# A fused attention and MLP block: three changes of order in the pairs of slots

### What does this kernel compute?

```python
x_tok = transpose(x.reshape(B, C, H * W), (0, 2, 1))
res = layernorm(x_tok, norm_w, norm_b)
q, k, v = (einsum('bsc,hcd->bshd', res, W) + b for W, b in ((Q_W, Q_b), (K_W, K_b), (V_W, V_b)))   # 8 heads of 32
attn = softmax(einsum('bshd,bthd->bhst', q, k) / sqrt(C), axis=-1)
o = einsum('bshd,hdc->bsc', einsum('bhst,bthd->bshd', attn, v), O_W) + O_b + x_tok
m = layernorm(o, ln2_w, ln2_b)
out = gelu(m @ W1.T + b1) @ W2.T + b2 + o          # exact gelu; back to B, C, H, W
```

### Which lines change?

Three things are moved, and nothing is added or removed. On GpSimd, the subtraction for the second half of `z_lo` is done ahead of the addition of slot 13 instead of slot 14, and the sum of squares of the second layernorm's first half ahead of slot 14 instead of 13. On VectorE, in every pair but 13, the second group of evacuations (tasks whose products fall in gaps 2 and 3) follows the maxima of the first end launch instead of preceding them. And `divide` moves from the end of pairs 0, 4, 8 and 12 to the middle of pairs 1, 5, 9 and 13.

```diff
--- before.py
+++ after.py
@@ -55,9 +55,9 @@
 AFTER_EIGHTH = {2: ["square1_0"], 3: ["square1_1"], 5: ["square2_0"], 7: ["square2_1"]}
 PAIR_SUMS = {0: [("mean", 1, 0), ("mean", 1, 1)],
              8: [("square", 1, 0), ("square", 1, 1), ("mean", 2, 0), ("mean", 2, 1)],
-             13: [("square", 2, 0)], 16: [("square", 2, 1)]}
+             14: [("square", 2, 0)], 16: [("square", 2, 1)]}
 NORMALISE = {5: (1, 0), 6: (1, 1), 9: (2, 0), 10: (2, 1)}
-Z_LO = {12: 0, 14: 1}
+Z_LO = {12: 0, 13: 1}
 GELU = {13}
 JOINS = {5: 1, 14: 0}
 
@@ -715,23 +715,23 @@
                     for n, i in mids:
                         take_max(n, i)
                     add_for(b, 2 * p + 1)
-                    for task in alone:
-                        if task in gaps[2] + gaps[3]:
-                            read_aux(task, b, par)
+                    second = [t for t in alone if t in gaps[2] + gaps[3]]
+                    u = ((2 * p - 2) // KT - 1) % UNITS
+                    if 2 * p % KT == 2 and has(b, "attend" if p > 1 else "tail"):
+                        divide(b if p > 1 else b - 1, u)
+                    for task in second if p in LATE else []:
+                        read_aux(task, b, par)
                     late = [t for t in LATE.get(p, []) if has(b, part_of(t))]
                     for task in late[:-1]:
                         read_aux(task, b, par)
                     for n, i in ends[:1]:
                         take_max(n, i)
-                    for task in scalar_first + late[-1:]:
+                    for task in ([] if p in LATE else second) + scalar_first + late[-1:]:
                         read_aux(task, b, par)
                     if p in NORMALISE and has(b, LAYERNORM_PART[NORMALISE[p][0]]):
                         normalise(b, *NORMALISE[p])
                     for n, i in ends[1:]:
                         take_max(n, i)
-                    u = (2 * p // KT - 1) % UNITS
-                    if 2 * p % KT == 0 and has(b, "attend" if p else "tail"):
-                        divide(b if p else b - 1, u)
 
             def add_for(b, s):
                 u, t = unit_of(s), s % KT - 1
```

### Where does the old version spend its time?

How to read it: one execution, slowest core, us unless ns; L and a number is a source line. 1 busy time by engine, 2 the same in 40 slices (tenths; PEclk the granted TensorE clock), 3 DMA queues, 4 the chain that set the end, 5 groups by cost and what they waited for, 6 DMA issues and landing times.

```text
span 2411.8 us, 32216 instructions
## 1 busy us (share of the span) xinstructions
PE 2194.2 (91%) x12112; PEld 758.3 (31%) x12112; DVE 1691.3 (70%) x1470; ACT 1510.8 (63%) x2599; POOL 1916.1 (79%) x573
## 2 busy tenths in 40 slices
PE   6688999999998999999899999989999999999887
PEld 3322333333233333323333332333333333332223
DVE  7866677677777767767776776767677676766644
ACT  3255676766657666666756666676666667666562
POOL 2278888979889798888979888897988889798720
PEclk8889999999999999999999999999999999999989
DMA  4002112111121201112110111211111120111101
GB/s 105 27 1 62 27 44 62 36 44 27 44 62 44 62 27 36 44 44 62 45 55 26 35 53 44 62 45 44 33 38 53 45 62 21 43 26 36 53 1 53
DMA packets 65735, 104.61 MB, mean 43 GB/s; under 512 B 23856, under 2 KB 24624, under 8 KB 65584
## 3 DMA queue, kind: packets, MB, share of 16 engines
q1 hardware_dynamic: 65584, 102.57, 15.2%
HBM read 35.14 MB, written 16.78 MB: 22 GB/s over the span
## 4 chain that ended last, share of the span: by engine, by line
PE 57%; DVE 16%; POOL 13%; ACT 9%; issue 4%; DMA 1%; ACTq 0%; POOLq 0%; DVEq 0%
PE aux_ps L799 26%; PE scores_t L799 15%; POOL exp_sum L371 11%; DVE maxima L644 10%; PE pv L799 9%; ACT expo L566 8%; PE scores_q L799 7%; POOL z_lo L459 2%; DVE y L668 2%; DVE k_lo L637 1%; DVE z L626 1%; DVE hidden L674 0%; DVE k_hi L634 0%; DVE x L617 0%; POOL pair_sum L357 0%
## 5 line engine op out<-in xcount | busy, mean ns | idle before, releaser
L566 ACT ACTIVATE expo<-scores_t 128x512 f32<-128x512 f32 x2048 | 1111.2, 595 | 718.9 <-PE scores_t L799 714.2
L644 DVE TENSOR_REDUCE maxima<-scores_q 128x3 f32<-128x1536 f32 (+1 forms) x688 | 1198.8, 1742 | 467.1 <-PE scores_q L799 467.1
L371 POOL TENSOR_TENSOR exp_sum<-exp_sum,expo 128x2048 f32<-128x2048 f32 x310 | 1404.8, 4531 | 91.7 <-ACT expo L566 64.3
L799 PE MATMUL scores_t<-q_stack,k_stack 97*128 97x512 f16 x2048 | 692.2, 392 | 51.0 <-ACT expo L566 24.5
L799 PE MATMUL pv<-expo,v_tok 128*32 128x512 f32 x4096 | 507.4, 614 | 0.0
L371 POOL TENSOR_TENSOR exp_sum<-expo 128x2048 f32<-128x2048 f32 x62 | 281.5, 4540 | 252.2 <-PE aux_ps L799 219.3
L799 PE MATMUL scores_q<-k_hi,q_hi 32*128 32x512 f16 x2048 | 275.6, 391 | 86.7 <-DVE maxima L644 64.4
L799 PEld LDWEIGHTS scores_t<-q_stack,k_stack 97*128 97x128 f16 x2048 | 169.7, 97 | 534.1 <-ACT expo L566 432.6
L799 PEld LDWEIGHTS scores_q<-k_hi,q_hi 32*128 32x128 f16 x2048 | 76.4, 91 | 543.2 <-issue 521.1
L799 PEld LDWEIGHTS pv<-expo,v_tok 128*32 128x32 f32 x4096 | 109.2, 111 | 224.5 <-issue 172.4
L799 PE MATMUL aux_ps<-pair_sum,mean_ones 128*128 128x256 f32 x512 | 150.7, 394 | 28.2 <-POOL pair_sum L357 16.4
(11 more groups left out here) (92 smaller groups left out, 1858.4 us busy)
## 6 DMA issues: line engine op xcount, KB each, us to landing
x<-in_x_dram SPq DMA_DIRECT2D x16, 1024.0 KB, 4.9
q_stack<-q_hi SPq DMA_DIRECT2D x256, 64.0 KB, 2.0
k_stack<-k_hi SPq DMA_DIRECT2D x256, 64.0 KB, 2.0
y<-in_x_dram SPq DMA_DIRECT2D x16, 1024.0 KB, 4.9
out_dram<-y SPq DMA_DIRECT2D x32, 512.0 KB, 2.8
k_stack<-k_lo SPq DMA_DIRECT2D x128, 64.0 KB, 2.0
q_stack<-q_lo SPq DMA_DIRECT2D x128, 64.0 KB, 2.0
expo<-in_L_conv_W_dram SPq DMA_DIRECT2D x2, 256.0 KB, 3.3
```

Of the source, the lines that this page charges most:

```text
L371: add(exp_sum[:], first, expo[:, t % RING], ALU.add).then_inc(tiles_added, 1)
L566: nc.scalar.activation(expo[:, s % RING, j, :], scores_t[:, (COL_TILES * s + j) % BANKS_T, :], ACT.Exp, scale=SCALE).then_inc(exp_ready, 1)
L644: nc.vector.tensor_reduce(maxima[:, of[0]:of[-1] + 1], scores_q[:, 0:len(of), :], AX.X, ALU.max).then_inc(max_ready, 1)
L799: return nc.tensor.matmul(dst, lhs, rhs, start=start, stop=stop, skip_group_check=True)
```

### How long did it take before?

| | before |
|---|---|
| median of 3 runs | 2413.58 us (2413.03 to 2414.0) |
| the profiled execution's own time | 2414.01 us |
| span of the profile | 2411.8 us |
| TensorE matmul busy (PE) | 2194.2 us, 91% |
| VectorE busy (DVE) | 1691.3 us, 70% |
| ScalarE busy (ACT) | 1510.8 us, 63% |
| GpSimd busy (POOL) | 1916.1 us, 79% |
| granted TensorE clock, mean | 0.97 |
| chain that ended last | PE 57%, DVE 16%, POOL 13%, ACT 9%, issue 4% |
| TensorE's waits for z_lo | 22.4 us in 14 waits |

### Did it help?

Run time stayed within half a per cent, up by 0.31%.

| | before | changed |
|---|---|---|
| median of 10 runs | 2414.09 us (2413.03 to 2418.91) | 2422.80 us (2417.83 to 2428.07) |
| ratio | 1 | 1.0031, 95% interval 1.0019 to 1.0043 |
| the profiled execution, its span | 2414.01 us, 2411.8 us | 2428.07 us, 2426.2 us |

The change makes the kernel slower by 0.31%. The profiled execution is the slowest of its ten. Some 4.0 us of its surplus come before the first SUM0 (153.66 us against 149.63 us), where the mean clock of the first 180 us was 0.82 against 0.84, largely in opening code that is not changed.

A forecast was written before the change was run, and what follows sets the result against it. TensorE was taken to set the pace nearly everywhere (91% busy), GpSimd's chain only from SUM0 to SUM1. Per image 1.5 - 0.4 - 0.6 = 0.5 us, multiplied by 15, gave 7 us in all: 2407 us, range 2395 to 2420 us.

The forecast's parts named there:

- the swap of maxima and evacuations: End launches of pairs 2, 3, 11, 14, 15: TensorE's waits for maxima shrink, 5 x 0.3 gives 1.5 us gained per image.
- the later division: The division (0.68 us) moves into idle VectorE time and frees pair 5's centring, but GpSimd's chain swallows that gain: 0.
- z_lo's idle time: Between SUM0 and SUM1, GpSimd reaches z_lo before z_hi's second half is done and idles about 1.2 us, perhaps 0.9.
- a gain in pair 5: Centring of pair 5 comes slightly earlier, so GpSimd's idle time is perhaps 0.9 us instead of about 1.2 us.
- SUM1's later start: Pair 8: slot 14's addition ends near 1038.6, SUM1 begins near 1038.8 instead of 1038.20; 0.6 us lost per image.
- The forecast of 0.5 us per image: Net gain per image: 1.5 from the swaps, less 0.4 in pair 1, less 0.6 for SUM1.
- 0.4 us for O0: Pair 1: MEAN1_1's subtractions now follow the maxima, until 1123.15, but O0 needs their bank at 1122.86; about 0.4 us lost.
- The strongest way to the other side: GpSimd idles 1.2 us, SUM1 slips 1.0 us, swaps give 0.2 us each: 2420 us; slower by over 0.2%: 0.21.

### Why was the prediction wrong?

Forecast were 2407 us, 7 us faster; measured were 2422.8 us, 8.7 us slower by medians, above the upper bound of 2420 us. The main cause: z_lo's second half, placed ahead of slot 13's addition, makes GpSimd idle 1.2 us for z_hi in the chain that ends in SUM1, and the longer wait of TensorE there (3.02 us) moves a stretch of the lower clock onto SUM1, which then takes up to 1.9 us longer. With z_lo's second half and the sum of squares put back and VectorE's two parts (the swap of maxima and evacuations, and the later division) kept, the kernel took 2391.4 us, a ratio of 0.9885 to the kernel before instead of 1.0031: in the changed kernel these two moves on GpSimd cost 1.46%, 35 us. About half of it (17 us) is the clock, as extra products in the wait showed, and about half the idle time. VectorE's two parts without the GpSimd moves win 1.15%, 28 us.

- **z_lo's idle time: the mechanism was right, the size too small.** The prediction let GpSimd idle 0.9 us and SUM1 start 0.6 us late. GpSimd idled 1.17 us, and SUM1 came 0.9 us late, counted from SUM0 (0.5 to 0.7 us against images in which the kernel before was itself slowed by the clock just ahead of SUM1). Against the kernel with z_lo and the sum of squares put back the full 1.2 us showed: 141.57 against 140.37 us for an image at the full clock. The 0.9 us had counted on a gain in pair 5 that the second half's z_hi would pass on. GpSimd's additions had nearly the same gain: the idle time was 1.22 us without VectorE's two parts and 1.17 us with them. The Trainium skill, "PSUM — Partial Sum Buffer", section "Engine vs sequencer instructions", says that GpSimd's queue is strictly first in, first out. The trace agrees: the exponentials of slot 13 were done at 1027.00 us, but their addition began only after z_lo, at 1035.23 us.
- **The step that failed: SUM1 was given a start, but no duration.** The sum added 0.6 us for SUM1's later start and took for granted that SUM1 then takes 2.18 us to the V product as before. It took 3.82 us in a typical image of the changed kernel's profile, and over 3 us in 11 of 13 steady images, with the granted clock at 0.50 to 0.68 after a wait of 3.02 us; such an image took 1.4 to 1.7 us longer than one at the full clock, for the most part. Six extra products that kept TensorE busy in that wait held the clock at 1.00 and brought the ratio from 1.0031 to 0.9959, 17 us. The prediction did see that the wait for z_lo turns into a wait for SUM1. It did not add the two up into one long wait, nor ask what followed short waits in the trace of before: there the clock was at 0.59 right behind the wait of 1.66 us for z_lo, and the slow stretch was mostly hidden by GpSimd's chain.
- **The forecast of 0.5 us per image was met at the full clock, by luck.** There an image takes 141.57 us, 0.50 us less than the 142.07 us of before. But the swap won slightly more than forecast, the division won 0.46 us where nothing was forecast, and the idle time cost twice its 0.6 us; the errors cancel. What was left out, the lower clock on SUM1, turned the sign.
- **The swap of maxima and evacuations: right.** Forecast were 1.5 us less 0.4 us for O0 per image, 1.1 us. The swap alone measured 1.24 us per image and a ratio of 0.9914: five distances of 0.33 us less, and 0.38 us more in pair 2 for O0.
- **The later division: forecast 0, measured 0.46 us per image** (ratio 0.9914 with the swap alone, 0.9885 with the later division too, on intervals that just overlap; the times per image carry it). Pair 1 gains 0.2 us. In pair 5 the gain was not swallowed: the first half of z_hi comes earlier as well, and a wait of 0.24 us of GpSimd for it vanishes.
- **The strongest way to the other side** was named as a later SUM1, for 2420 us. The place was right. It was priced by 1.0 us of lateness and weaker swaps. In fact the swaps were strong, and the cost was 1.2 us of idle time and some 1.6 us of slow clock in most images.

Open is when exactly the clock falls. With the same wait of 3.02 us, SUM1 was slow in 11 of 13 steady images of the changed kernel's profile and in 4 of 13 where z_lo and the sum of squares alone were moved. Each is one profiled execution, and the changed kernel's is the slowest of ten that spread over 10 us. The runs point the same way: moved alone, the two GpSimd items cost 0.65%, 16 us, about the idle time and no more, and the mean clock stayed at 0.971 to 0.977, against 0.966 to 0.971 in the changed kernel. So the 1.46% holds only together with VectorE's parts, and why the clock falls more often with them is not shown.

### What carries over to other kernels?

Before an operation is moved ahead on an in-order engine that a chain runs through, compare the time at which its input is ready with the time at which the engine would come to it; if the input is later, the difference is added to the chain in full, and taking a consumer's wait away wins nothing while the same engine's next result is waited for. When waits of TensorE merge into one, price the work behind the wait at the lower clock too, and look at which work that will be. Parts of a change with opposite signs are best measured apart, each on both sides: here one won 1.15% alone, the other cost 0.65% alone, and yet together they lost 0.31%, because how often the clock fell depended on both.

### What did the runs show of the hardware?

A stretch at the lower clock costs by where it falls. The kernel before had 10 such stretches between 320 and 2100 us and the changed one 11, 34 and 41 us long in all. Before, where it lay on products that GpSimd's chain hid, an image with one took 0.2 to 0.5 us longer than one without; in the changed kernel, where it lay on SUM1, 1.4 to 1.7 us longer, for the most part. Work whose result nobody uses made the kernel faster: 2.75 us of it in the wait of 3.0 us ahead of SUM1 won 0.72% of the changed kernel's time, and twice as much work there (5.34 us) lost 0.41% (ratios 1.0031, 0.9959 and 1.0072). A 128x256 fp32 product of TensorE shows as two passes of 0.22 us each. An addition of 128x2048 fp32 on GpSimd took 4.53 us; the Trainium skill, "GPSIMD Engine Reference", section "Elementwise — side-by-side cycle accounting", gives 4497 ns for an fp32 `tensor_tensor` addition with N = 2048, and the trace agrees.
